# Gated feed-forward of the first half in three 512-column pieces instead of six of 256, with another order of the last stage

### What does this kernel compute?

```python
def _L0_ffn_ref(x, w_gate, w_up, w_down):          # HIDDEN = 384, SCALE = 1/127
    wg, wu, wd = w_gate * SCALE, w_up * SCALE, w_down * SCALE
    gate = jnp.einsum('bsd,hd->bsh', x, wg)
    up = jnp.einsum('bsd,hd->bsh', x, wu)
    h = jax.nn.silu(gate) * up
    return jnp.einsum('bsh,dh->bsd', h, wd)

x = x + _L0_xattn_ref(_layernorm(x), ctx_512, itok_BxS2xS_0_7, proj_in, proj_out)
x = x + _L0_ffn_ref(_layernorm(x), w_gate, w_up, w_down)
```

### Which lines change?

The feed-forward of the first half is made of three pieces of 512 columns instead of six of 256; the second half keeps its six pieces of 256. A 512-column piece takes two whole PSUM banks for gate and up, where a 256-column piece shared one bank. The buffers `sg` and `prod` become 512 wide and fewer (3 and 4). `down` of the first half sums in one bank of 512 columns, one ScalarE copy and one GpSimd addition finish it, and one store takes it out. The order of the last stage is new on all four engines: on TensorE both turns of the sum now follow the first and the second piece, and `down(0)` and `down(1)` stand between the `gate_up`s; on VectorE the statistics of the third quarter stand before `multiply(0)`. GpSimd takes five of nine `lo_prod`, three of them 512 wide, instead of eight of twelve.

```diff
...
     SPARE = (M - CH - 1) % HB
-    PR = 6
+    PR = 4
+    SR = 3
     MR = 3
...
     QUARTERS = T // Q
-    K = QUARTERS * FC
-    BY_POOL = (0, 1, 2, 3, 4, 5, 7, 9)
+    PIECES = [(slice(0, N), c) for c in range(FC)] + [
+        (slice(q * Q, (q + 1) * Q), c) for q in range(2, QUARTERS) for c in range(FC)]
+    K = len(PIECES)
+    AFTER = [0, 0, 1, 2, 2, 3, 3, 4, 5]
+    BY_POOL = (0, 1, 2, 3, 5)
...
         hl = sb("hl", [P, HR, N], f32r)
-        sg = sb("sg", [P, HR, Q])
-        prod = sb("prod", [P, PR, Q])
-        fh = sb("fh", [P, K, Q], f32r)
-        fl = sb("fl", [P, K, Q], f32r)
+        sg = sb("sg", [P, SR, N])
+        prod = sb("prod", [P, PR, N])
+        fh = sb("fh", [P, FC * T], f32r)
+        fl = sb("fl", [P, FC * T], f32r)
         res = sb("res", [P, T])
...
         def ffn_block(b):
...
+        def width(k):
+            return PIECES[k][0].stop - PIECES[k][0].start
+        def gate_and_up(k):
+            if k < FC:
+                return up_ps[2 * (k % 2)][:, :], up_ps[2 * (k % 2) + 1][:, :]
+            b = up_ps[(k - 1) % len(up_ps)]
+            return b[:, 0:Q], b[:, Q:N]
+        def piece(t, k):
+            c = FC * N + (k - FC) * Q if k >= FC else k * N
+            return t[:, c:c + width(k)]
+        def result_sum(r):
+            return outp[r % 2][:, 0:N if r == 0 else Q]
+        def result_cols(r):
+            return PIECES[FC * r][0]
         def hi_taken(engine, k):
...
             sp.dma_start(rstd_bc[:, :], rstd_dram.rearrange("t p -> (t p)").partition_broadcast(P)).then_inc(rstd_in, 16)
-            for q in range(QUARTERS):
-                if q < QUARTERS - 2:
-                    sp.wait_ge(res_ready, q + 1)
+            for r in range(3):
+                if r == 0:
+                    sp.wait_ge(res_ready, 1)
                 else:
-                    sp.wait_ge(res_last, q - QUARTERS + 3)
-                sp.dma_start(quarter(out_feat, q), quarter(res, q)).then_inc(stored, 16)
-            sp.wait_ge(stored, 16 * QUARTERS)
+                    sp.wait_ge(res_last, r)
+                c = result_cols(r)
+                sp.dma_start(out_feat[:, c], res[:, c]).then_inc(stored, 16)
+            sp.wait_ge(stored, 16 * 3)
...
         def _(pool):
...
             def lo_prod(k):
                 pool.wait_ge(fh_ready, k + 1)
-                nc.gpsimd.tensor_tensor(fl[:, k, :], prod[:, k % PR, :], fh[:, k, :].bitcast(f32),
+                nc.gpsimd.tensor_tensor(piece(fl, k), prod[:, k % PR, 0:width(k)], piece(fh, k).bitcast(f32),
                                         ALU.subtract).then_inc(fl_pool_ready, 1)
-            def add_rest(q):
-                pool.wait_ge(sum_scaled, q + 1)
-                nc.gpsimd.tensor_tensor(quarter(res, q), quarter(res, q), quarter(scaled, q),
-                                        ALU.add).then_inc(res_ready, 1)
+            def add_rest():
+                pool.wait_ge(sum_scaled, 1)
+                nc.gpsimd.tensor_tensor(half(res, 0), half(res, 0), scaled[:, :], ALU.add).then_inc(res_ready, 1)
...
             accumulate(STEPS - 1, slice(Q, N))
+            reciprocal_root(LN2 + 1)
             lo_prod(0)
-            reciprocal_root(LN2 + 1)
+            reciprocal_root(LN2 + 2)
             lo_prod(1)
             lo_prod(2)
-            reciprocal_root(LN2 + 2)
             lo_prod(3)
-            lo_prod(4)
-            add_rest(0)
-            for k in (5, 7, 9):
-                lo_prod(k)
-            add_rest(1)
+            lo_prod(5)
+            add_rest()
...
         def _(act):
...
             def silu(k):
                 act.wait_ge(up_done, k + 1)
-                if k >= HR:
-                    act.wait_ge(prod_ready, k - HR + 1)
-                nc.scalar.activation(sg[:, k % HR, :], up_ps[k % HR][:, 0:Q], ACT.Silu,
+                if k >= SR:
+                    act.wait_ge(prod_ready, k - SR + 1)
+                nc.scalar.activation(sg[:, k % SR, 0:width(k)], gate_and_up(k)[0], ACT.Silu,
                                      scale=SCALE).then_inc(sg_ready, 1)
             def hi_prod(k):
                 act.wait_ge(prod_ready, k + 1)
-                nc.scalar.activation(fh[:, k, :], prod[:, k % PR, :], ACT.Copy).then_inc(fh_ready, 1)
-            def scale_sum(q):
-                act.wait_ge(down_done, FC * (q + 1))
-                nc.scalar.activation(quarter(res, q), outp[q % 2][:, 0:Q], ACT.Copy,
+                nc.scalar.activation(piece(fh, k), prod[:, k % PR, 0:width(k)], ACT.Copy).then_inc(fh_ready, 1)
+            def scale_sum():
+                act.wait_ge(down_done, FC)
+                nc.scalar.activation(half(res, 0), result_sum(0), ACT.Copy,
                                      scale=SCALE * SCALE).then_inc(sum_scaled, 1)
...
             silu(0)
+            silu(1)
             hi_prod(0)
-            silu(1)
+            hi_norm(LN2 + 1)
+            hi_prod(1)
             silu(2)
-            hi_prod(1)
             silu(3)
+            hi_norm(LN2 + 2)
+            silu(4)
             hi_prod(2)
-            silu(4)
-            hi_norm(LN2 + 1)
             hi_prod(3)
             silu(5)
+            silu(6)
             hi_prod(4)
-            silu(6)
-            scale_sum(0)
-            hi_norm(LN2 + 2)
+            hi_prod(5)
             silu(7)
+            hi_prod(6)
+            scale_sum()
             silu(8)
-            for k in range(5, 8):
-                hi_prod(k)
-            for k in range(9, K):
-                silu(k)
-                hi_prod(k - 1)
-            scale_sum(1)
-            hi_prod(K - 1)
+            hi_prod(7)
+            hi_prod(8)
...
         def _(dve):
...
             def accumulate(n, c):
...
                     lo_taken(dve, k - PR)
-                nc.vector.tensor_tensor(prod[:, k % PR, :], up_ps[k % HR][:, Q:N], sg[:, k % HR, :],
+                nc.vector.tensor_tensor(prod[:, k % PR, 0:width(k)], gate_and_up(k)[1], sg[:, k % SR, 0:width(k)],
                                         ALU.mult).then_inc(prod_ready, 1)
             def lo_prod(k):
                 hi_taken(dve, k)
-                nc.vector.tensor_tensor(fl[:, k, :], prod[:, k % PR, :], fh[:, k, :].bitcast(f32),
+                nc.vector.tensor_tensor(piece(fl, k), prod[:, k % PR, 0:width(k)], piece(fh, k).bitcast(f32),
                                         ALU.subtract).then_inc(fl_ready, 1)
-            def finish(q):
-                dve.wait_ge(down_done, FC * (q + 1))
-                nc.vector.scalar_tensor_tensor(out=quarter(res, q), in0=outp[q % 2][:, 0:Q],
-                                               scalar=SCALE * SCALE, in1=quarter(acc, q),
+            def finish(r):
+                dve.wait_ge(down_done, FC * (r + 1))
+                c = result_cols(r)
+                nc.vector.scalar_tensor_tensor(out=res[:, c], in0=result_sum(r), scalar=SCALE * SCALE, in1=acc[:, c],
                                                op0=ALU.mult, op1=ALU.add).then_inc(res_last, 1)
...
             apply_gate(STEPS - 1, right)
+            layernorm_stats(LN2 + 1)
             multiply(0)
-            layernorm_stats(LN2 + 1)
+            normalise_tiles(LN2 + 1)
             multiply(1)
+            layernorm_stats(LN2 + 2)
+            lo_norm(LN2 + 1)
+            normalise_tiles(LN2 + 2)
             multiply(2)
-            normalise_tiles(LN2 + 1)
-            layernorm_stats(LN2 + 2)
             multiply(3)
-            lo_norm(LN2 + 1)
+            lo_norm(LN2 + 2)
             multiply(4)
-            normalise_tiles(LN2 + 2)
             multiply(5)
-            lo_norm(LN2 + 2)
-            for k in range(6, 9):
-                multiply(k)
+            multiply(6)
+            lo_prod(4)
+            multiply(7)
             lo_prod(6)
-            multiply(9)
-            multiply(10)
+            multiply(8)
+            lo_prod(7)
             lo_prod(8)
-            multiply(11)
-            lo_prod(10)
-            lo_prod(11)
-            finish(QUARTERS - 2)
-            finish(QUARTERS - 1)
+            finish(1)
+            finish(2)
...
         def _(pe):
...
             def gate_up(k):
-                q, c = k // FC, k % FC
+                cols, c = PIECES[k]
+                r = k // FC
                 if k == 0:
                     pe.wait_ge(w_lo, 2 * E + 3)
-                if k == HR - 1:
-                    pe.wait_ge(gated_ready, STEPS + 1)
-                elif k < HR:
                     pe.wait_ge(hl_ready, M)
                     pe.wait_ge(mask_ready, STEPS - 1)
-                else:
-                    pe.wait_ge(prod_ready, k - HR + 1)
-                xh, xl = (quarter(t, QUARTERS + q) for t in (nh, nl))
-                blocks = [(quarter(up_ps[k % HR], b), slice((b * FC + c) * P, (b * FC + c + 1) * P))
-                          for b in range(2)]
+                if AFTER[k]:
+                    pe.wait_ge(prod_ready, AFTER[k])
```

(51 more changed lines are left out.)

### What does the profiler show before the change?

One profiled execution on the slowest core, in us unless ns is written; L12 is line 12 of the kernel. 1 busy time (PEld: TensorE's weight loads), 2 busy tenths in 40 slices (PEclk: granted clock), 3 DMA queues, 4 the chain that ended last, 5 costly groups with the idle time before them and its releaser, 6 DMA issues.

```text
span 73.1 us, 1255 instructions
## 1 busy us (share of the span) xinstructions
PE 68.8 (94%) x359; PEld 55.8 (76%) x359; DVE 61.6 (84%) x141; ACT 50.7 (69%) x108; POOL 52.7 (72%) x59
## 2 busy tenths in 40 slices
PE   5999998999979999999999999999999999999950
PEld 2158875888748787767888888888889999999940
DVE  0035999999999999999987999999998799959770
ACT  1728875997987976799893554698774277889700
POOL 5136669726999749899986293899999578958710
PEclk9999999999999999999999999999999999999998
DMA  0999999970000000000012000000000000002024
GB/s 4 256 309 262 290 387 396 401 288 26 0 0 0 0 0 13 4 0 0 1 40 103 0 0 0 0 0 13 0 0 0 0 0 0 0 0 77 4 72 144
DMA packets 3614, 5.65 MB, mean 77 GB/s; under 512 B 404, under 2 KB 1688, under 8 KB 3608
## 3 DMA queue, kind: packets, MB, share of 16 engines
q1 hardware_dynamic: 3320, 5.31, 21.2%
q10 hardware_dynamic: 288, 0.26, 1.1%
HBM read 5.05 MB, written 0.53 MB: 76 GB/s over the span
## 4 chain that ended last, share of the span: by engine, by line
PE 75%; DVE 8%; DMA 6%; ACT 3%; issue 2%; SPq 2%
PE hid L903 11%; PE hid L907 11%; PE hid L904 11%; PE outp L907 10%; PE outp L904 10%; PE outp L903 10%; DMA cw<-ctx_kt 6%; PE gate_ps L899 5%; DVE hl L714 4%; ACT hh L527 2%; DVE chl_ps L695 2%; PE tr_ps L867 1%; DVE chl L689 1%; SPq L283 1%; SPq L290 1%
## 5 line engine op out<-in xcount | busy, mean ns | idle before, releaser
L527 ACT ACTIVATE hh<-hid 128x512 fp32r<-128x512 f32 x31 | 18.3, 597 | 7.0 <-PE hid L907 6.0
L714 DVE SCALAR_TENSOR_TENSOR hl<-hid,hh 128x512 fp32r<-128x512 f32 x31 | 20.8, 680 | 0.9 <-ACT hh L527 0.8
L384 POOL TENSOR_TENSOR acc<-acc,gated 128x512 f32<-128x512 f32 (+1 forms) x14 | 17.3, 1237 | 5.1 <-DVE gated L725 4.9
L903 PE MATMUL hid<-nh,weh 128*128 128x512 f32 x29 | 12.1, 417 | 0.5 <-DVE hl L714 0.5
L907 PE MATMUL outp<-hl,weh 128*128 128x512 f32 (+1 forms) x32 | 12.3, 384 | 0.0
L904 PE MATMUL outp<-hh,wel 128*128 128x512 f32 (+1 forms) x32 | 12.3, 384 | 0.0
L903 PE MATMUL outp<-hh,weh 128*128 128x512 f32 (+1 forms) x32 | 12.3, 383 | 0.0
L907 PE MATMUL hid<-nl,weh 128*128 128x512 f32 x29 | 11.5, 395 | 0.0
L904 PE MATMUL hid<-nh,wel 128*128 128x512 f32 x29 | 11.3, 391 | 0.0
L521 ACT ACTIVATE gbc<-gate_ps 128x512 f32<-128x512 f32 x16 | 9.5, 591 | 1.4 <-PE gate_ps L899 1.4
L707 DVE SCALAR_TENSOR_TENSOR msk<-ids,chl_ps 128x512 fp32r<-128x512 int32 x15 | 10.0, 675 | 0.0
(11 more groups left out here) (119 smaller groups left out, 152.8 us busy)
## 6 DMA issues: line engine op xcount, KB each, us to landing
we<-w_experts SPq DMA_DIRECT2D x6, 256.0 KB, 7.0
wf<-w_ffn SPq DMA_DIRECT2D x1, 576.0 KB, 7.8
cw<-ctx_kt SPq DMA_DIRECT2D x2, 256.0 KB, 5.6
ids<-ids_kt SPq DMA_DIRECT2D x2, 256.0 KB, 7.0
xt<-x_tok SPq DMA_DIRECT2D x2, 256.0 KB, 7.5
out_feat<-res SPq DMA_DIRECT2D x4, 128.0 KB, 1.7
we<-w_experts ACTq DMA_DIRECT2D x2, 128.0 KB, 3.2
xf<-x_feat SPq DMA_DIRECT2D x2, 128.0 KB, 3.1
```

The lines of the kernel that those rows point to most:

```text
L384: nc.gpsimd.tensor_tensor(a, before, gated[:, n % 2, c], ALU.add).then_inc(acc_done, 1)
L527: nc.scalar.activation(hh[:, m % HR, :], hid_bank(m)[:, :], ACT.Relu).then_inc(hh_ready, 1)
L714: nc.vector.scalar_tensor_tensor(out=hl[:, m % HR, :], in0=hid_bank(m)[:, :], scalar=0.0, in1=hh[:, m % HR, :].bitcast(f32), op0=ALU.max, ...
L903: nc.tensor.matmul(dst, wh, xh, start=start, stop=False)
```

### How fast was the old version?

| | |
|---|---|
| median of 3 runs | 74.57 us (74.39 to 74.83) |
| profiled execution, own time | 74.89 us |
| its span | 73.1 us |
| PE busy | 68.8 us (94%) |
| DVE busy | 61.6 us (84%) |
| ACT busy | 50.7 us (69%) |
| POOL busy | 52.7 us (72%) |
| granted TensorE clock, mean | 0.997 |
| chain that ended last | PE 75%; DVE 8%; DMA 6%; ACT 3%; issue 2%; SPq 2% |

### What happened to the run time?

The edit cost 0.66% of the run time.

The changed kernel takes 75.16 us as the median of its runs against 74.56 us, 1.0066 times the kernel before (95% interval 1.0045 to 1.0088): slower by 0.49 us (0.34 to 0.66). The ratio leaves out the slow executions, those more than 1.5% above the fastest of their kernel (six of the twenty of the changed kernel), which the two medians include.

The account below looks back on a forecast made before the run. TensorE was taken to bound the last stage; waits of 0.25 + 0.2 + 0.1 + 0.15 us less 0.27 us saved gave +0.43 us, hence 75.0 us, range 74.4 to 75.5 us.

Parts of the forecast that it names:

- TensorE bounds the stage, and the gain is bounded by its own work: Last stage: TensorE is always busy, so 27 wide matmuls (6.21 us) for 54 narrow ones (6.48 us) save at most 0.27 us.
- gate_up(2) waits 0.25 us for a multiply that stands behind the statistics: Before gate_up(2) on TensorE: multiply(0), queued behind the third quarter's statistics on VectorE, is ready at 60.0 us; wait 0.25 us.
- down(0) waits 0.2 us for its rest from GpSimd: Inside down(0), at 61.6 us: its rest starts near 61.0 us and takes 1.24 us on GpSimd; wait 0.2 us.
- The third quarter's split comes 0.1 us late behind it: After down(0): the split of the third quarter's normalised tiles comes some 0.1 us late for TensorE.
- The end costs 0.15 us: Piece 8's silu, multiply, hi_prod, lo_prod hide behind six downs, not seven, beside a 512-wide GpSimd addition: about 0.15 us.
- The waits add up to the loss: Whole last stage: waits of 0.25, 0.2, 0.1 and 0.15 us less the 0.27 us saved make +0.43 us.
- the two early terms: The forecast waits on piece 0's path: 0.25 us before gate_up(2) and 0.2 us inside down(0).

### Why the forecast of a slower kernel was right, and where its sum was not

The forecast was 75.0 us, 0.43 us slower; measured were 75.16 us, slower by 0.49 us (0.34 to 0.66). **The main cause: TensorE, which never waited in this stage before, waits 0.83 us in it now, against 0.22 us that wide matmuls save.** The stage from its first to its last matmul grew from 13.68 to 14.28 us. Two of the three waits come from piece 0, whose rest is ready 2.65 us later than before while TensorE has no more work in front of its use; the third comes from the wide GpSimd addition at the end. Point by point:

- *TensorE bounds the stage, and the gain is bounded by its own work.* Right. A 512-column matmul took 0.232 us and two of 256 columns 0.240 us, at a granted clock of 1.00 in both kernels. The saving was put at 0.27 us from rows rounded to 0.23 and is 0.22 us. With statistics, reciprocal roots and the addition left out of the wide kernel, the stage took 13.69 us: the saving, less one wait of 0.23 us.
- *gate_up(2) waits 0.25 us for a multiply that stands behind the statistics.* Right: 0.26 us.
- *down(0) waits 0.2 us for its rest from GpSimd.* Right in place, 0.28 us. The rest is ready 5.67 us after the stage begins; with the multiply, the rounding and the rest of this piece in halves, and the first half's rounding ahead of `silu(1)`, it was ready after 5.10 us, and this wait was gone.
- *The third quarter's split comes 0.1 us late behind it.* Failed: no wait stands there. The split was ready at 62.10 us and first used at 62.30 us, because the wait in `down(0)` had held TensorE back by 0.3 us.
- *The end costs 0.15 us.* Right in place, undersized: 0.29 us. The 512-wide GpSimd addition runs from 68.17 to 69.47 us, and VectorE's subtraction beside it takes 0.84 us. Without the addition it takes 0.42 us, TensorE waits nowhere there, and the stage is 14.02 us, 0.26 us shorter. The Trainium skill says, in SBUF — State Buffer, section "SBUF: two separate sides", that VectorE and GpSimd share a pair of SBUF ports under an exclusive lock, which a VectorE operation with two SBUF inputs also wants against a GpSimd operation that reads SBUF, and that the second to start is blocked for the whole instruction of the first. The trace agrees within 0.14 us: blocked until 69.47 us and then 0.42 us would end at 69.89 us, and it ended at 69.75 us.
- *The waits add up to the loss.* As a sum along TensorE this held: 0.26 + 0.28 + 0.29 - 0.22 = 0.61 us for 0.60 us of stage. The forecast had put `down(0)` at 61.6 us with the wait before `gate_up(2)` already behind it, so it counted nothing twice. But the two early terms are not prices that can be saved one by one. With half of `gate_up(2)` in a free bank its wait of 0.26 us vanished, the one in `down(0)` grew to 0.55 us, and the stage stayed at 14.28 us. With piece 0 in halves the wait in `down(0)` vanished, another of 0.23 us appeared at `gate_up(3)`, and the stage was 14.32 us. With the multiply ahead of the statistics the stage was 15.16 us.

That the total came so near is partly luck: the saving was 0.05 us too high, the waits in `down(0)` and at the end 0.08 and 0.14 us too low, and the 0.1 us that did not come made up for part of it. Of the stage's 0.60 us the sum was 0.17 us short.

The two early waits are one shortage, on the way of piece 0 from `gate_up(0)` to its rest. In the kernel before this rest, the turn back of the third quarter, its use and its split stand here:

```profile
58.83 0.73 POOL L396 TENSOR_TENSOR fl<-prod,fh 128x256 fp32r<-128x256 f32 x1 [0.38 <-ACT fh L538]
...
61.29 0.38 PE L867 MATMUL tr_ps<-ident,xn 128*128 128x128 f32 x2
...
61.75 0.28 PE L907 MATMUL outp<-fl,wfh 128*128 128x256 f32 x1
...
62.20 0.41 DVE L684 TENSOR_TENSOR nl<-tr_ps,nh 128x256 fp32r<-128x256 f32 x1
...
62.82 0.28 PE L907 MATMUL chl_ps<-nl,wfh 128*128 128x256 f32 x1
```

The rest of piece 0 was ready 59.56 - 56.54 = 3.02 us after the stage began, and TensorE came to use it after 61.75 - 56.54 = 5.21 us: 2.19 us to spare. In the changed kernel it is ready after 5.67 us, while the work that TensorE has ahead of its use is 61.72 - 55.99 = 5.73 us less waits of 0.26 us and, up to that point of `down(0)`, 0.19 us: 5.28 us, 0.39 us too little. With the lag of the next matmul behind the ready rest and the wider spacing after it, 0.55 us are lost on it. By the two timelines, of the 2.65 us by which the rest comes later the wider `gate_up(0)`, `silu`, multiply, rounding and subtraction take 1.90 us (0.66 + 0.21 + 0.27 + 0.21 + 0.55), and the new order 0.74 us (0.42 us for the multiply behind the statistics, 0.32 us for the rounding behind `silu(1)`). By this count it needed both: with the 1.90 us alone the rest would be ready after 4.92 us, in time. In line with it, in the wide kernel without the statistics and with the rounding ahead of `silu(1)` neither early wait was left.

The third quarter is a second way beside it. From its turn back on TensorE to its split being ready pass 62.61 - 61.29 = 1.32 us before and 62.10 - 60.85 = 1.25 us after. From that turn back to the first matmul that uses the split TensorE has 62.82 - 61.29 = 1.53 us of work before, and after 62.30 - 60.85 = 1.45 us, of which 0.3 us are the wait in `down(0)`: 1.15 us, 0.1 us too little. That stays hidden while `down(0)` waits, and it came out as 0.23 us at `gate_up(3)` where `down(0)` no longer waited.

What stays open: timed ratios do not resolve the variants with wide pieces from each other; the separations above rest on the length of the stage, in one profile each. No run puts narrow pieces into the new order, or wide ones into the old order of all engines, so the shares of width and order are counted and not shown. With the same work left out, the wide kernel took 1.0048 and the narrow one 0.9936 times the kernel before, with stages of 13.69 and 13.68 us. Most of that difference, 0.44 us, lies ahead of the stage, in unchanged code, and no run explains it. For the same reason the agreement of 0.49 us of time with 0.60 us of stage is not closer than some tenths.

### What carries over to other kernels?

Widening pieces on an engine that is already busy without a gap gives back only what two narrow instructions cost more than a wide one, here 3%, while every hop of the other engines grows by what the added columns take (VectorE's multiply from 0.42 to 0.69 us, GpSimd's subtraction from 0.73 to 1.28 us). Before adding up the waits of a new schedule, count for each value that crosses engines the time it needs and the matmuls that stand between its start and its use: where such paths run side by side, the largest deficit sets the loss (here 0.39 us by the count and 0.55 us in waits), and their waits cannot be saved one by one. A wait far from them counts by itself, as the one at the end did (0.26 us). A wait that vanishes in one place is worth something only if the stage gets shorter.

### What was not expected of the hardware?

A VectorE subtraction with both operands in SBUF took 0.42 us alone and 0.84 us beside a GpSimd addition, so a 1.30 us instruction off the critical path cost the stage 0.26 us. And the moment at which the last stage began, behind the same code, moved by 1.07 us between the profiles of eight kernels, from 55.99 to 57.06 us, about twice the effect that was to be explained.
